# Last tile's first two quarters: ninth product left in PSUM, two planes added to it by TensorE, taken out by ScalarE; some steps placed elsewhere in the tile order

## Chip, cores and metric

One NeuronCore of a Trainium2 chip (trn2). The metric is device time in microseconds of one execution; of the kernel before there are three runs, with a median of 725.28 us (723.54 to 725.59).

## The reference, cut to what matters

Input x is 32 images of 64 channels, 56 by 56, float32. Two residual stages follow each other:

```
def _L0_conv_ref(x, ...):              # on _gn(x), 32 groups of 2 channels
    h = sign(sign(x));  h = depthwise 3x3 (h, sign(dw_weight), padding 1)
    h = bn(prelu(h));   h = sign(h)
    h = einsum('bchw,oc->bohw', h, sign(pw_weight))
    return bn(prelu(h)) + x
def _L1_conv_ref(x, W, b):             # on _gn(x)
    filters = einsum('bchw,oc->bohw', x, W) + b      # 9 filters a pixel
    return sum(3x3 patches of x * filters, over the 9 taps)
x = x + _L0_conv_ref(_gn(x), ...)
x = x + _L1_conv_ref(_gn(x), W, b)
```

The second stage makes, for each channel and pixel, nine filter values (one per tap k) from all 64 channels, multiplies each by the neighbour pixel of that tap and adds the nine products to x.

## The kernel before, in words

**Tiles.** A tile is two images, 128 partitions; there are 16 (t0 to t15). A tile has four quarters of 14 rows (784 columns), and a quarter nine units, one for each tap, so a tile has 36 units and the whole course 576. Tile 15 quarter 2 tap 3 is written 15/2:3 here.

**One unit.** TensorE (`unit`, line 482) makes the filter values of one tap and quarter in one of four PSUM slots (two banks each) from `q` and a copy of it with the image halves exchanged, `mirror`, which DMAs from SyncE's queue fill; eight float32 matmul records are one unit. VectorE (`product`, line 921, recorded at L939) adds the bias, multiplies by the shifted `q` and writes the product to plane k of `prod` (three buffers of nine planes). A unit needs a slot that is free: `slots_in_turn` (line 265) works out in Python which earlier use it follows, and `wait_slot` (line 450) waits for the end of that use.

**The sum of a quarter's nine products.** GpSimd lets a DMA add planes 0 to 2 to planes 3 to 5 (`fold`, L384). What follows depends on the quarter:
- quarters 1 to 3 of tiles 0 to 14 (`on_pool`): ScalarE adds the mean to plane 8 (`add_mean`); GpSimd adds planes 6 to 8 to 3 to 5 (`add_wide`, L402, 2352 columns), plane 5 to 3 (`add35`, L415), and planes 3 and 4 into `ob` (`final`, L426).
- kept quarters (`is_kept`: quarter 0 of every tile, and 1 to 3 of tile 15): the ninth product stays in its PSUM slot. VectorE adds it and the mean to plane 7 (`pair`, L953) and so frees the slot; GpSimd adds 7 to 6 (`add_early`, L393), 5 and 6 to 3 and 4 (`add_wide`, L408, 1568 columns), then `final`.
- tile 15 quarter 3: instead of GpSimd, TensorE adds planes 0 to 5 in a PSUM slot by matmuls with the identity (`add_to_last`, L520, after units 3:3, 3:4, 3:5 and 3:8), and VectorE adds planes 6 and 7 in `last_quarter` (L962, L966), whose result is the last that is stored.
- `in_banks` names quarters summed in a further way; `SUMMED` and `SUMMED_LAST` are empty, so none is. The code for it is there: after units k=2 and k=3 of the next quarter, TensorE adds plane 7 and plane 6 to the slot of the ninth product (`add_in_banks`, line 501, two float32 matmuls of 392 columns each), ScalarE adds the mean and writes plane 6 (`take_from_banks`, line 740), and GpSimd's `add_wide` and `final` follow as in a kept quarter. The slot is free when ScalarE has taken it.

VectorE's product k=3 of a quarter waits until the quarter three before it is in `ob` (`summed`, line 934), for its buffer is written there.

**The first stage** of a tile (its statistics, `signs`, four jobs of depthwise and pointwise matmuls, `x1_sum`) runs beside the units of the tiles before. A job is: depthwise on TensorE in three parts (L541), two sign activations on ScalarE (`conv_act`), pointwise on TensorE (L560), `relu_act` on ScalarE, `add_h` on TensorE (L573), `x1_sum` on VectorE (L913). Statistics pass through ScalarE, VectorE (`mean`, `var`, L790) and GpSimd (`rstd0`, `rstd1`, L369 and L371).

**The order.** Every engine walks one list of units from -76 on, and issues at each unit what `COURSE`, `EARLY` (tiles 0 to 2) and `PROLOGUE` (lines 996 to 1087) place there, in the order of its loop. A place is a unit counted from the tile's own first. These numbers set only the order on each engine; semaphores set the times. All activations of ScalarE are recorded at L601.

```
def in_banks(g):
    return g % QUARTERS in (SUMMED if g < (TILES - 1) * QUARTERS else SUMMED_LAST)
def is_kept(g):
    return not on_pool(g) and not in_banks(g)
```

Of the kernel before, what the change touches and what calls it, by code (L numbers as in the profile page):

```python
# [19 lines left out]
def preact_involution_kernel(nc, x, dw, a1, gam1, bet1, mu1, var1, pw, a2, gam2, bet2, mu2, var2, W, b, out):  # L20
# [23 lines left out]
    with ExitStack() as ctx:  # L44
# [153 lines left out]
        def in_banks(g):  # L198

            return g % QUARTERS in (SUMMED if g < (TILES - 1) * QUARTERS else SUMMED_LAST)  # L200

# [808 lines left out]
 'job3': -26,  # L1010
 'sum1': -16,
 'mean1': -15,
 'square1': -14,
 'var1': -11,
 'rstd1': -8,
 'q0': -11,
# [28 lines left out]
     'square0': -82,  # L1045
     'var0': -82,
     'rstd0': -82,
     'scales0': -78,
     'inv_z': -36,
     'ratio': -35,  # L1050
     'job0': -37,
     'job1': -29,
     'job2': -24,
     'job3': -18,
# [4 lines left out]
     'rstd1': -8,  # L1059
     'q0': -8,  # L1060
     'q1': -7,
     'inverse': -5},
 2: {'sum0': -62,
     'mean0': -59,
     'sign0': -58,
# [14 lines left out]
 'turn_w': -43,  # L1080
 'copy_w': -45,
 'signs_rest': -43,
 'square_0': -57,
 'square_1': -53,
 'square_2': -52,
 'square_3': -47,
# [14 lines left out]
LATE_ADD_DELAY = 22  # L1101
POOLED = 1, 2, 3
SUMMED = ()
SUMMED_LAST = ()
BANK_DELAY = 11
TAKE_DELAY = 13
DW_OVER = 4
# [25 lines left out]
```

## Time and profile before

| | |
|---|---|
| median of 3 runs | 725.28 us (723.54 to 725.59) |
| the profiled execution | 727.71 us, span 725.8 us |
| busy: GpSimd, VectorE, TensorE, ScalarE | 636.0, 659.6, 608.0, 499.9 us |
| mean granted TensorE clock | 0.980 of full speed |
| DMA | 142.10 MB, mean 196 GB/s |

PE is TensorE, PEld its weight loads, DVE VectorE, ACT ScalarE, POOL GpSimd, SP SyncE; SPq and the like are sequencers. Times are microseconds from the start of the span. A row of the timeline is: start, time to the end of the last of its instructions, engine, line, operation, output<-input, shapes, count, and in brackets the idle time ahead of it with what ended it. Successive instructions of an engine overlap a little in the records: a product lasts 1.03 us and the next starts 0.94 to 0.95 us after it. The clock of 1.00 is 2.4 GHz, of 0.50 it is 1.2 GHz.

### The profile page before, as it was taken

The numbers are of one execution on the slowest core, as the hardware profiler recorded it, in microseconds if no ns is written. First come the engines' busy times: TensorE is split into PE (matmuls) and PEld (weight loads), VectorE is DVE, ScalarE is ACT, GpSimd is POOL, SyncE is SP. The second block draws the span as 40 slices with busy tenths as digits, with TensorE's granted clock in tenths as the row PEclk, the third lists the DMA queues.
The fourth block names the chain that finished last, engine by engine and source line by source line (L and its number), as shares of the span: only waits on it lengthen the run. The fifth ranks groups of instructions, "written<-read, shape, count | busy, mean of one in ns | idle before, by whom it ended". The sixth has DMA issues, their size and how long they took to land.

```text
span 725.8 us, 18653 instructions
## 1 busy us (share of the span) xinstructions
PE 608.0 (84%) x8001; PEld 258.9 (36%) x8001; DVE 659.6 (91%) x984; ACT 499.9 (69%) x627; POOL 636.0 (88%) x330
## 2 busy tenths in 40 slices
PE   2649789889898988898898988888888889898777
PEld 1324333333334333343433333343333334342313
DVE  4939889999999999999999999999989999999986
ACT  6957896868778596868769696867849686735100
POOL 2003589999999999999999999999989999999997
PEclk9969999999999999999999999999999999999999
DMA  5246596998999899898989899898979987898974
GB/s 204 82 136 109 100 269 150 190 244 186 253 196 252 187 217 234 166 259 186 267 181 248 191 205 230 186 256 189 257 162 207 226 186 166 185 202 172 205 157 136
DMA packets 34279, 142.10 MB, mean 196 GB/s; under 512 B 3348, under 2 KB 11540, under 8 KB 32276
## 3 DMA queue, kind: packets, MB, share of 16 engines
q0 software_dynamic: 17232, 75.87, 58.7%
q1 hardware_dynamic: 16940, 65.03, 25.2%
q8 instruction: 63, 1.03, 0.5%
q14 instruction: 20, 0.16, 0.1%
q10 hardware_dynamic: 24, 0.00, 0.0%
HBM read 26.03 MB, written 25.69 MB: 71 GB/s over the span
## 4 chain that ended last, share of the span: by engine, by line
POOL 71%; issue 9%; DVE 9%; ACT 5%; PE 4%; DMA 1%; SPq 0%; POOLq 0%; DVEq 0%; ACTq 0%
POOL prod L402 29%; POOL ob L426 13%; POOL prod L415 11%; POOL prod L384 7%; POOL prod L408 7%; DVE prod L939 5%; POOL st L371 2%; PE tap_ps L498 2%; ACT unused L601 2%; PE tap_ps L520 1%; POOL st L369 1%; DVE xb L913 1%; DMA xb<-in_x_dram 1%; ACT ab L601 1%; ACT signs L601 1%
## 5 line engine op out<-in xcount | busy, mean ns | idle before, releaser
L498 PE MATMUL tap_ps<-q,w_t 64*64 64x392 f32 x2304 | 468.4, 504 | 57.7 <-DVE prod L939 31.4
L939 DVE SCALAR_TENSOR_TENSOR prod<-tap_ps,bias,q 128x784 f32<-128x784 f32 x493 | 486.0, 1025 | 32.7 <-PE tap_ps L498 21.3
L498 PE MATMUL tap_ps<-mirror,w_t 64*64 64x392 f32 x2304 | 462.9, 504 | 0.0
L498 PEld LDWEIGHTS tap_ps<-q,w_t 64*64 64x64 f32 x2304 | 154.9, 133 | 259.8 <-DVE prod L939 185.7
L402 POOL TENSOR_TENSOR prod<-prod 128x2352 f32<-128x2352 f32 x45 | 233.6, 5192 | 0.0
L601 ACT ACTIVATE ab<-tap_ps,col 128x784 bf16<-128x784 f32 x128 | 120.8, 995 | 57.0 <-PE tap_ps L541 56.3
L541 PE MATMUL tap_ps<-signs,dw_diag 64*64 64x392 bf16 x2304 | 135.2, 338 | 16.9 <-DVE prod L939 12.5
L498 PEld LDWEIGHTS tap_ps<-mirror,w_t 64*64 64x64 f32 x2304 | 139.3, 133 | 0.4 <-issue 0.4
L426 POOL TENSOR_TENSOR ob<-prod 128x784 f32<-128x784 f32 x63 | 133.0, 2111 | 4.3
L541 PEld LDWEIGHTS tap_ps<-signs,dw_diag 64*64 64x64 bf16 x2304 | 71.4, 109 | 106.6 <-issue 56.1
L384 POOL DMA_DIRECT2D prod<-prod x63 | 78.1, 1240 | 33.1 <-DVE prod L939 29.8
L415 POOL TENSOR_TENSOR prod<-prod 128x784 f32<-128x784 f32 x45 | 104.1, 2314 | 0.0
L601 ACT ACTIVATE unused<-xb,st 128x3136 bf16<-128x3136 f32 x31 | 91.5, 2953 | 0.5
L601 ACT ACTIVATE st<-st 128x1 f32<-128x1 f32 x176 | 36.4, 238 | 72.9 <-POOL st L371 62.0
L601 ACT ACTIVATE tap_ps<-tap_ps,col 128x784 f32<-128x784 f32 x64 | 62.1, 972 | 30.8 <-PE tap_ps L560 30.7
L408 POOL TENSOR_TENSOR prod<-prod 128x1568 f32<-128x1568 f32 x18 | 70.9, 3936 | 0.1
L913 DVE SCALAR_TENSOR_TENSOR xb<-tap_ps,st,xb 128x784 f32<-128x784 f32 x64 | 65.5, 1025 | 1.2 <-PE tap_ps L573 1.0
L939 DVE SCALAR_TENSOR_TENSOR prod<-tap_ps,st,q 128x784 f32<-128x784 f32 x64 | 65.6, 1024 | 0.0
L601 ACT ACTIVATE q<-xb,st 128x1568 f32<-128x1568 f32 x32 | 54.1, 1698 | 0.5
L601 ACT ACTIVATE signs<-xb,st 128x3136 bf16<-128x3136 f32 (+5 forms) x20 | 47.5, 2389 | 0.5
L601 ACT ACTIVATE prod<-prod,st 128x784 f32<-128x784 f32 x45 | 42.4, 941 | 3.0 <-DVE prod L939 3.0
L601 ACT ACTIVATE unused<-xb 128x3136 bf16<-128x3136 f32 (+1 forms) x16 | 42.3, 2646 | 1.4 <-DMA xb<-in_x_dram 1.4
(115 smaller groups left out, 333.4 us busy)
## 6 DMA issues: line engine op xcount, KB each, us to landing
prod<-prod POOLq DMA_DIRECT2D x63, 1176.0 KB, 10.3
out_dram<-ob SPq DMA_DIRECT2D x31, 784.0 KB, 5.9
xb<-in_x_dram SPq DMA_DIRECT2D x15, 1568.0 KB, 12.4
mirror<-q SPq DMA_DIRECT2D x64, 203.0 KB, 4.5
xb<-in_x_dram SPq DMA_DIRECT2D x2, 784.0 KB, 5.8
out_dram<-ob SPq DMA_DIRECT2D x2, 392.0 KB, 2.3
prod<-in_L_conv_W_dram SPq DMA_DIRECT2D x1, 288.0 KB
prod<-in_L_conv_pw_weight_dram SPq DMA_DIRECT2D x1, 32.0 KB
```

The costliest lines, as they stand in the source:

```text
L369: pool.tensor_scalar(s_(t, var), s_(t, own), s_(t, other), EPS * N_GROUP, ALU.add, ALU.add).then_inc(var_done, 1)
L371: pool.tensor_tensor(s_(t, power), s_(t, var), minus_half[:, 0:1], ALU.pow).then_inc(pow_done, 1)
L384: pool.dma_start(prod[:, g % BUFS, 3:6, :], prod[:, g % BUFS, 0:3, :], accum_op=ALU.add, max_dma_last_dim=6 * QP).then_inc(folded[g % BUFS ...
L402: pool.tensor_tensor(pr[:, 3:6, :], pr[:, 3:6, :], pr[:, 6:9, :], ALU.add).then_inc(summed_wide, 1)
L408: pool.tensor_tensor(pr[:, 3:5, :], pr[:, 3:5, :], pr[:, 5:7, :], ALU.add).then_inc(summed_wide, 1)
L415: pool.tensor_tensor(pr[3], pr[3], pr[5], ALU.add).then_inc(summed35, 1)
L426: pool.tensor_tensor(ob[:, qq, :], pr[3], pr[4], ALU.add).then_inc(summed, 1)
L498: mm = pe.matmul(rows3(tap_ps[to, slot, side, 0:CH]), w_t[own, k, :], moving, start=True, stop=True)
L541: mm = pe.matmul(rows3(banks[to, image, 0:CH]), dw_diag[own, k, own], signs[own, t.par, first:first + ROWS, dx:dx + WD], start=(k == 0), s ...
L601: return nc.scalar.activation(o, i, f, **kw)
L913: v.scalar_tensor_tensor(xj, tap_ps[:, slot, :, 0:CH], s_(t, RATIO), xj, ALU.mult, ALU.add, accum_out=sums[:, t.par, j:j + 1]).then_inc(x1 ...
L939: v.scalar_tensor_tensor(place.rearrange("p j (a b) -> p j a b", b=WD), psum.rearrange("p j (a b) -> p j a b", b=WD), s_(t, B4) if k == 4 ...
```

## The change

Quarters 0 and 1 of tile 15 are summed as `in_banks` has it, and no longer kept: their two `pair` steps and two `add_early` steps go; four additions of a plane on TensorE and two `take_from_banks` on ScalarE come. Eight places move: `square1` of tiles 2 to 15 from -14 to -12; of tile 1 `scales0` from -78 to -75, `ratio` from -35 to -36, `job0` from -37 to -39, `inverse` from -5 to -6; and in the prologue `square_0` from -57 to -58.

```diff
--- before.py
+++ after.py
@@ -1010,7 +1010,7 @@
  'job3': -26,
  'sum1': -16,
  'mean1': -15,
- 'square1': -14,
+ 'square1': -12,
  'var1': -11,
  'rstd1': -8,
  'q0': -11,
@@ -1045,10 +1045,10 @@
      'square0': -82,
      'var0': -82,
      'rstd0': -82,
-     'scales0': -78,
+     'scales0': -75,
      'inv_z': -36,
-     'ratio': -35,
-     'job0': -37,
+     'ratio': -36,
+     'job0': -39,
      'job1': -29,
      'job2': -24,
      'job3': -18,
@@ -1059,7 +1059,7 @@
      'rstd1': -8,
      'q0': -8,
      'q1': -7,
-     'inverse': -5},
+     'inverse': -6},
  2: {'sum0': -62,
      'mean0': -59,
      'sign0': -58,
@@ -1080,7 +1080,7 @@
  'turn_w': -43,
  'copy_w': -45,
  'signs_rest': -43,
- 'square_0': -57,
+ 'square_0': -58,
  'square_1': -53,
  'square_2': -52,
  'square_3': -47,
@@ -1101,7 +1101,7 @@
 LATE_ADD_DELAY = 22
 POOLED = 1, 2, 3
 SUMMED = ()
-SUMMED_LAST = ()
+SUMMED_LAST = 0, 1
 BANK_DELAY = 11
 TAKE_DELAY = 13
 DW_OVER = 4
```

## Rows read from the trace of the kernel before

**Rows 1.** The page, busy time, share of the span and instructions

```profile
PE 608.0 (84%) x8001; PEld 258.9 (36%) x8001; DVE 659.6 (91%) x984; ACT 499.9 (69%) x627; POOL 636.0 (88%) x330
```

**Rows 2.** The page, the chain that ended last, shares by engine

```profile
POOL 71%; issue 9%; DVE 9%; ACT 5%; PE 4%; DMA 1%; SPq 0%; POOLq 0%; DVEq 0%; ACTq 0%
```

**Rows 3.** The waits of GpSimd from 109 us to the end: total, times, longest

```profile
POOL prod L384 <- DVE prod L939: 3.4, 3, 2.6
```

**Rows 4.** The chain of waits from 46 to 58 us: start, us, what

```profile
47.60 0.98 PE tap_ps L541 x12
48.58 1.31 PE tap_ps L498 x8
```

**Rows 5.** The timeline of VectorE at tile 0's first units

```profile
47.73 1.03 DVE L939 SCALAR_TENSOR_TENSOR prod<-tap_ps,bias,q 128x784 f32<-128x784 f32 x1 [7.91 <-PE tap_ps L498]
48.68 0.15 DVE L899 RECIPROCAL st<-st 128x1 f32<-128x1 f32 x1
49.94 1.03 DVE L939 SCALAR_TENSOR_TENSOR prod<-tap_ps,bias,q 128x784 f32<-128x784 f32 x1 [1.11 <-PE tap_ps L498]
50.89 0.20 DVE L904 TENSOR_SCALAR st<-st,col 128x1 f32<-128x1 f32 x1
52.11 1.98 DVE L939 SCALAR_TENSOR_TENSOR prod<-tap_ps,bias,q 128x784 f32<-128x784 f32 x2 [1.01 <-PE tap_ps L498]
...
57.78 1.03 DVE L939 SCALAR_TENSOR_TENSOR prod<-tap_ps,bias,q 128x784 f32<-128x784 f32 x1
```

**Rows 6.** The timeline of ScalarE, tile 1's first job

```profile
50.91 1.90 ACT L601 ACTIVATE ab<-tap_ps,col 128x784 bf16<-128x784 f32 x2 [4.95 <-PE tap_ps L541]
54.47 0.98 ACT L601 ACTIVATE tap_ps<-tap_ps,col 128x784 f32<-128x784 f32 x1 [1.66 <-PE tap_ps L560]
```

**Rows 7.** The timeline of VectorE in the prologue: tile 0's first two x1 sums

```profile
24.98 1.03 DVE L913 SCALAR_TENSOR_TENSOR xb<-tap_ps,st,xb 128x784 f32<-128x784 f32 x1
...
27.50 1.03 DVE L913 SCALAR_TENSOR_TENSOR xb<-tap_ps,st,xb 128x784 f32<-128x784 f32 x1
```

**Rows 8.** The timeline of TensorE in the prologue: pointwise matmuls of tile 0's third job

```profile
27.96 0.36 PE L560 MATMUL tap_ps<-ab,pw_a 64*64 64x392 bf16 x4 [1.26 <-ACT ab L601]
```

**Rows 9.** The timeline of GpSimd, rstd0 of tile 3

```profile
109.23 0.30 POOL L369 TENSOR_SCALAR st<-st 128x1 f32<-128x1 f32 x1 [1.43 <-DVE st L790]
```

**Rows 10.** The timeline of GpSimd from 684 us to its end

```profile
684.63 2.31 POOL L415 TENSOR_TENSOR prod<-prod 128x784 f32<-128x784 f32 x1
687.09 1.85 POOL L426 TENSOR_TENSOR ob<-prod 128x784 f32<-128x784 f32 x1
...
694.79 2.33 POOL L415 TENSOR_TENSOR prod<-prod 128x784 f32<-128x784 f32 x1
696.60 2.32 POOL L393 TENSOR_TENSOR prod<-prod 128x784 f32<-128x784 f32 x1
698.41 2.30 POOL L426 TENSOR_TENSOR ob<-prod 128x784 f32<-128x784 f32 x1
...
719.70 1.83 POOL L426 TENSOR_TENSOR ob<-prod 128x784 f32<-128x784 f32 x1
```

**Rows 11.** The timeline of VectorE, tile 15 from its third quarter on

```profile
695.57 1.02 DVE L953 SCALAR_TENSOR_TENSOR prod<-tap_ps,st,prod 128x784 f32<-128x784 f32 x1
...
700.74 1.03 DVE L939 SCALAR_TENSOR_TENSOR prod<-tap_ps,bias,q 128x784 f32<-128x784 f32 x1 [2.27 <-POOL ob L426]
...
722.01 0.97 DVE L966 SCALAR_TENSOR_TENSOR ob<-tap_ps,prod 128x784 f32<-128x784 f32 x1
```

**Rows 12.** The timeline of TensorE, plane 0 of the last quarter

```profile
708.42 1.58 PE L520 MATMUL tap_ps<-prod,ident_f 128*128 128x392 f32 x4
```

**Rows 13.** Windows of TensorE: length, busy (count), granted clock, DMA share, GB/s

```profile
46.00:51.50 5.50, 5.49 (x48) 0.50 0.87 327
...
676.00:680.00 4.00, 4.00 (x33) 0.57 1.06 187
680.00:700.00 20.00, 16.76 (x165) 1.00 0.82 175
```

## The prediction

> **What bounds the kernel now.** I read the busy times first, then the chain of waits, then the timelines at both ends. VectorE is busy longest, GpSimd a little less [rows 1], so shares alone do not name the bound. The chain that ended last does: GpSimd holds 71% of it [rows 2], and from 109 us to the end GpSimd waited only 3.4 us for VectorE's products, 2.6 us of it at once [rows 3]. In the middle GpSimd's own list of additions sets the pace. A change can pay in three ways: fewer GpSimd steps on the path, an earlier moment at which GpSimd becomes saturated, or a shorter end after its last step that anyone waits for. This change leaves tiles 0 to 14 as they are between, so only the start and the last tile count.
>
> **Places that change no order.** I put the places into every engine's list by hand. `square1` of tiles 2 to 15 moves past nothing: ScalarE has no step between unit -14, where the relu of a later tile's first job stands ahead of it either way, and unit -12. `scales0` of tile 1 passes nothing either. Both cost and bring 0. SyncE's and GpSimd's lists change by no move, so no DMA passes another.
>
> **`inverse` and `ratio` of tile 1.** `inverse` goes ahead of one product, and the small ScalarE step behind it goes ahead of the two sign activations of tile 2's first job. That delays them by some 0.3 us, and the relu of that job stands behind another tile's full-width sum anyway: 0 taken. If the cover is gone it costs 0.3. `ratio` (0.20 us) now comes ahead of the second product, where VectorE waited 1.11 us [rows 5].
>
> **`square_0`** goes ahead of tile 0's first x1 sum. The two sums start 2.52 us apart, of which a sum holds about 1.0 [rows 7], so the piece is 1.5 to 1.6 us and the first sum ends near 27.5 instead of 26.0. TensorE's pointwise for the third job needs that slot, but started only at 27.96, when ScalarE's activations let it [rows 8]. Cover 0.45 us: 0 taken; the gain is at most the 0.1 us by which VectorE stood ready, the loss 0.1.
>
> **`job0` of tile 1, two units earlier.** This is the one move with weight. Two of its three depthwise parts stood between TensorE's first three units; now all three run in the long pause before those units, while the copy of `q` is under way. TensorE runs at half clock there: granted 0.50 in the 5.5 us from 46.0 [rows 13], the 1.2 GHz level, and a part lasts 0.98 us where a unit lasts 1.31 [rows 4]. VectorE waited 1.11 us for the second unit and 1.01 us for the third [rows 5], 2.12 in all; that is what can be won.
> - Second product: 49.94 - 0.98 = 48.96. VectorE ends the first at 48.68 and has 0.15 + 0.20 us of small steps, so it starts at about 49.0.
> - Third: 1.31 later at TensorE's pace, 50.3 instead of 52.11. Waits about 0.3.
> - Fourth: again a unit at low clock, 51.6; waits about 0.35.
> - The pointwise matmuls now stand behind the fourth unit. Their input is early: ScalarE had stood idle 4.95 us before these activations [rows 6] and would end them near 47.9. The relu (0.98 us) then holds TensorE before the fifth or sixth unit. I give 0.15 us for this at VectorE.
> - The first x1 sum of tile 1 moves ahead of product 5: same length, other place.
>
> The eight steps from 47.73 to 57.78 had 2.12 us of waits; now 0.8 us. The product that started at 57.78 starts at 56.45: **gain 1.3 us**. Bounds: 0 (what was won is given back to the relu wait) and 2.1 (all waits). Does it reach GpSimd? Behind it the order is the old one on all engines, and the chain to 109 us consists of VectorE, ScalarE, TensorE and GpSimd steps that all start from this point; the last time that GpSimd waits in it is 109.23, for a statistic of VectorE [rows 9]. So all of it moves to the front, and GpSimd's saturated stretch starts 1.3 us earlier.
>
> **The last tile.** GpSimd's list near the end was: add35 of 14/3 at 694.79, `add_early` of 15/0 at 696.60, final of 14/3 at 698.41, done at 700.7 [rows 10]. VectorE's product 15/2:3 waited 2.27 us for exactly this final and started at 700.74 [rows 11]. Without `add_early` the final comes straight behind add35. It needs its result, though, so it does not start 1.81 us earlier: the pair at 684.63 and 687.09 shows what happens without a step between them, 2.46 us from start to start and 1.85 us for the final [rows 10]. So it starts at 697.25, ends at 699.10, and VectorE starts at 699.12 instead of 700.74: **gain 1.6 us**. Bounds: 1.4 (a long final) to 1.8 (the full step).
>
> The two `pair` steps cost VectorE 0.95 us each, but give nothing: one stood ahead of 15/1:3, which already started as the final before it ended (687.09 + 1.85 = 688.94 [rows 10]), the other (695.57) ahead of this wait. They become waiting time, and that is the cover for what TensorE gets.
>
> **What is added.** Four planes on TensorE, each two float32 matmuls over 128 rows; the same kind lasts 1.58 us [rows 12], so 3.2 us a quarter. They stand behind units 15/1:2 and 1:3, and 2:2 and 2:3; what queues behind them are the next units, and VectorE waits for those. In 15/1: the pair at 695.57 [rows 11] stands two steps of 0.945 behind the ninth product of its quarter, and a quarter with its pair is ten steps, 9.45; so the ninth product of 15/0 ends near 694.6 - 9.45 = 685.2. Plane 7 then runs to 686.8, unit 1:3 (0.65, half of 1.31) to 687.5, plane 6 to 689.0; unit 1:4 is ready some 1.0 later, near 690.0, against 689.9 when VectorE wants it: 0.1 us late. In 15/2 VectorE stands before 2:3 anyway. It would reach it at 697.5 and may start at 699.1, so up to 1.6 us of lateness is hidden. The ninth product's slot stays taken until ScalarE is through, in my count at 690.0 and 699.5; units 1:8 and 2:8 want it, later. ScalarE is idle there; an activation of 784 columns out of PSUM lasts 0.98 us [rows 6]. GpSimd's `add_wide` of both quarters wants the result only after 698. Taken: 0; bounds 0 and 0.5 of loss. The second missing `add_early` lets GpSimd end early, but its last final (719.70) was already ahead of VectorE's last step at 722.01 [rows 10, 11]. The fold DMA of 15/2 then becomes what GpSimd waits for, still before that. From 15/2:3 on the path is as before: products, the pair of 15/2, then TensorE's six planes, then two VectorE sums and the store. It just comes 1.6 us earlier.
>
> **The sum.** 1.3 + 1.6 = 2.9 us from the profiled execution's 727.71 (span 725.8): 724.8 and 722.9. That execution is 2.4 us above the median; the single 2.6 us wait [rows 3] may be why, and another execution need not have it. On the median: 725.28 - 2.9 = **722.4 us**. What a measurement of this kernel can tell from no change is about 0.3%, 2.2 us: faster means below 723.1.
>
> **Rivals.**
> - *Only the end pays.* TensorE's order at the start turns the won waits into waits for the relu, or for a clock that stays at the low level longer. For it: pointwise and relu are now closer to VectorE's needs. Against: ScalarE stands idle there [rows 6]. Time: 725.28 - 1.6 = 723.7, no change by the bound. Chance 0.21.
> - *Only the start pays.* The late TensorE additions use up the 1.6 us of cover and the gain behind it. Time: 725.28 - 1.3 = 724.0. Chance 0.09.
> - *Nothing reaches the end*, 725.3: both of these. Chance 0.05.
> - *Slower: the clock falls during the additions.* Place: units 15/1:2 to 15/3:0, with one slot fewer and so more and shorter bursts on TensorE. In the window from 676 to 680 the granted clock was 0.57 after a pause [rows 13]. If it stays at 1.2 GHz, half the time at that level is lost: a stretch of 4 us loses 2 us, which the cover nearly holds. To end slower by 0.3% the loss must exceed 1.6 + 2.9 + 2.2 = 6.7 us, so the low level must last more than 13 us; over the 19.4 us of the two quarters (685.2 to 704.6) it would lose 9.7, 8.1 behind the cover, for 730.5. Against: the clock was 1.00 from 680 to 700, where TensorE waits for VectorE all the time [rows 13]. Chance of over 0.3% slower, with all smaller causes: 0.06. The Trainium skill (TensorE: Matmul & The Clock Gate, section "A second HAM failure mode: psum-queue depth-cycling") states that short idle gaps between groups of matmuls, as PSUM buffers are cycled, can make the clock fall back again and again. By that rule this rival happens. The trace does not agree so far: 1.00 in the very stretch with such gaps.
>
> **The numbers.** The forecast of both gains has 0.59; it gives 722.4, within 720.8 to 723.6 by its bounds. The range for 8 in 10 goes on to the cases with one gain and to none, and downward to a start that wins 2.1 and an execution as low as the lowest shown (1.7 under the median): 720.5 to 725.3. Faster by over 0.3%: 0.6, nearly all of the forecast and the lucky part of the one-gain cases; within 0.3%: 0.34; slower: 0.06.
>
> **What would show it.** Right: the second product follows the first by about 1.3 us and the third by another 1.3; ScalarE's activations of tile 1's first job start near 46.0; GpSimd's wait at 109.23 comes near 107.9. In the last tile no L393 stands between L415 and L426; the wait before 15/2:3 is for GpSimd and 1.6 us long or less; four additions (L507) of about 1.5 us lie in quarters 1 and 2, and from 15/2:3 to the end the distance is the old one. Wrong: VectorE waits for TensorE for over 1.6 us in 15/1 or 15/2; or the first saturated step of GpSimd comes where it came before; or VectorE is released in time, and the last store comes late by another wait, of GpSimd for the fold.

## The result, and the profile after

The changed kernel takes 722.65 us (median of 20 runs, 721.11 to 725.56), the one before 725.29 us (20 runs). The ratio is 0.9964, with a 95% interval of 0.9955 to 0.9974: 2.6 us less. The forecast was 722.4.

The profiled execution has a span of 720.7 us against 725.8, so 5.1 us less, twice what the runs show. Where it fell off, from GpSimd's and VectorE's rows: up to the statistic of tile 3 at GpSimd (it starts at 106.97 and not at 109.23) 2.26 us; from there to add35 of 14/3, which took 585.56 us before and 584.29 now, 1.27 us; and from add35 to the start of the last VectorE step, 27.22 us before and 25.62 now, 1.60 us. The middle part is no work of the change: the same stretch took 582.4 to 583.7 us in nine other profiles and 585.6 in a tenth, so both of these executions lost time there. The first part is partly such an accident too.

The page after, busy times and the shares of the chain. VectorE is busy 2.0 us less, about two `pair` steps, and GpSimd 3.2 us less, somewhat under two `add_early` steps of 1.8 us. TensorE's mean granted clock is 0.987 (0.980 before), and the shares moved by 2% of the span at most:

```profile
PE 609.0 (85%) x8017; PEld 258.6 (36%) x8017; DVE 657.6 (91%) x982; ACT 501.9 (70%) x629; POOL 632.8 (88%) x328
...
POOL 73%; issue 9%; DVE 8%; ACT 5%; PE 2%; DMA 2%; SPq 0%; POOLq 0%; DVEq 0%; ACTq 0%
```

The timeline of VectorE at tile 0's first units, to be read against [rows 5]. The second product follows straight behind the first and two small steps, and there is no wait in brackets up to the eighth product, which starts at 55.52 (53.63 plus two steps) instead of 57.78:

```profile
47.56 1.03 DVE L939 SCALAR_TENSOR_TENSOR prod<-tap_ps,bias,q 128x784 f32<-128x784 f32 x1 [7.91 <-PE tap_ps L498]
48.52 0.15 DVE L899 RECIPROCAL st<-st 128x1 f32<-128x1 f32 x1
48.70 0.21 DVE L904 TENSOR_SCALAR st<-st,col 128x1 f32<-128x1 f32 x1
48.83 2.99 DVE L939 SCALAR_TENSOR_TENSOR prod<-tap_ps,bias,q 128x784 f32<-128x784 f32 x3
51.74 1.03 DVE L939 SCALAR_TENSOR_TENSOR prod<-tap_ps,st,q 128x784 f32<-128x784 f32 x1
52.68 1.03 DVE L913 SCALAR_TENSOR_TENSOR xb<-tap_ps,st,xb 128x784 f32<-128x784 f32 x1
...
53.63 2.91 DVE L939 SCALAR_TENSOR_TENSOR prod<-tap_ps,bias,q 128x784 f32<-128x784 f32 x3
```

The timeline of ScalarE for tile 1's first job: the activations that came at 50.91 [rows 6] now start at 45.71, and the relu waits for TensorE 3.24 us.

```profile
45.71 1.88 ACT L601 ACTIVATE ab<-tap_ps,col 128x784 bf16<-128x784 f32 x2
50.83 0.98 ACT L601 ACTIVATE tap_ps<-tap_ps,col 128x784 f32<-128x784 f32 x1 [3.24 <-PE tap_ps L560]
```

The timeline of GpSimd, the statistic of tile 3 [rows 9], 2.26 us earlier, with the same wait ahead of it:

```profile
106.97 0.30 POOL L369 TENSOR_SCALAR st<-st 128x1 f32<-128x1 f32 x1 [1.42 <-DVE st L790]
```

The timeline of GpSimd in the last tile. Between add35 of 14/3 and its final there is no L393 any more. The final starts 2.47 us behind add35 and lasts 1.84, as the pair of rows for 14/2 had it [rows 10]:

```profile
691.26 2.33 POOL L415 TENSOR_TENSOR prod<-prod 128x784 f32<-128x784 f32 x1
693.73 1.84 POOL L426 TENSOR_TENSOR ob<-prod 128x784 f32<-128x784 f32 x1
695.54 3.53 POOL L408 TENSOR_TENSOR prod<-prod 128x1568 f32<-128x1568 f32 x1
...
712.78 1.84 POOL L426 TENSOR_TENSOR ob<-prod 128x784 f32<-128x784 f32 x1
```

The timeline of VectorE there. The waits for GpSimd before 15/1:3 and 15/2:3 are in brackets. The product at 686.59 (15/1:4) starts 0.2 us later than the one before it allows: this is the only delay of VectorE by TensorE's additions that the rows show. From 15/2:3 (695.61) to the last step (716.88) it is 21.27 us, as before (700.74 to 722.01 [rows 11]):

```profile
685.43 1.03 DVE L939 SCALAR_TENSOR_TENSOR prod<-tap_ps,bias,q 128x784 f32<-128x784 f32 x1 [0.88 <-POOL ob L426]
686.59 1.03 DVE L939 SCALAR_TENSOR_TENSOR prod<-tap_ps,st,q 128x784 f32<-128x784 f32 x1
...
695.61 1.03 DVE L939 SCALAR_TENSOR_TENSOR prod<-tap_ps,bias,q 128x784 f32<-128x784 f32 x1 [1.39 <-POOL ob L426]
...
715.86 0.98 DVE L962 SCALAR_TENSOR_TENSOR tap_ps<-tap_ps,prod 128x784 f32<-128x784 f32 x1 [1.44 <-PE tap_ps L520]
716.88 0.97 DVE L966 SCALAR_TENSOR_TENSOR ob<-tap_ps,prod 128x784 f32<-128x784 f32 x1
```

The timelines of TensorE (one quarter's additions of planes 7 and 6) and of ScalarE (its two takes), then windows of TensorE (length, busy, granted clock, DMA share, GB/s). A plane lasts 1.58 us as predicted; the clock is 1.00, which is 2.4 GHz, from 680 on, but TensorE is busy 19.77 of 20 us where it was 16.76 [rows 13]:

```profile
681.79 1.58 PE L507 MATMUL tap_ps<-prod,ident_f 128*128 128x392 f32 x4
...
684.12 1.58 PE L507 MATMUL tap_ps<-prod,ident_f 128*128 128x392 f32 x4
```

```profile
685.74 0.92 ACT L601 ACTIVATE prod<-tap_ps,st 128x784 f32<-128x784 f32 x1 [13.70 <-PE tap_ps L507]
695.41 0.92 ACT L601 ACTIVATE prod<-tap_ps,st 128x784 f32<-128x784 f32 x1 [8.75 <-PE tap_ps L507]
```

```profile
671.00:680.00 9.00, 8.74 (x84) 0.83 1.01 229
680.00:700.00 20.00, 19.77 (x165) 1.00 0.81 165
```

### The profile page after: what moved, and what is told of

It is laid out like the page before. It is cut to its first block, busy times and chain, and to the rows that moved or that the text cites. A ratio compares the mean times of both kernels' runs of the same rounds, so it can differ in the third digit from the quotient of the medians.

```text
span 720.7 us, 18683 instructions
## 1 busy us (share of the span) xinstructions
PE 609.0 (85%) x8017; PEld 258.6 (36%) x8017; DVE 657.6 (91%) x982; ACT 501.9 (70%) x629; POOL 632.8 (88%) x328
## 4 chain that ended last, share of the span: by engine, by line
POOL 73%; issue 9%; DVE 8%; ACT 5%; PE 2%; DMA 2%; SPq 0%; POOLq 0%; DVEq 0%; ACTq 0%
POOL prod L402 29%; POOL ob L426 13%; POOL prod L415 11%; POOL prod L408 9%; POOL prod L384 7%; DVE prod L939 4%; POOL st L371 2%; ACT unused L601 2%; POOL st L369 1%; PE tap_ps L541 1%; DVE xb L913 1%; DMA xb<-in_x_dram 1%; PE tap_ps L498 1%; ACT ab L601 1%; ACT q L601 1%
## 5 line engine op out<-in xcount | busy, mean ns | idle before, releaser
L601 ACT ACTIVATE ab<-tap_ps,col 128x784 bf16<-128x784 f32 x128 | 120.8, 995 | 50.9 <-PE tap_ps L541 50.3
L541 PE MATMUL tap_ps<-signs,dw_diag 64*64 64x392 bf16 x2304 | 133.1, 335 | 17.0 <-DVE prod L939 12.5
```

The costliest lines, as they stand in the source:

```text
L541: mm = pe.matmul(rows3(banks[to, image, 0:CH]), dw_diag[own, k, own], signs[own, t.par, first:first + ROWS, dx:dx + WD], start=(k == 0), s ...
L601: return nc.scalar.activation(o, i, f, **kw)
```

## The experiments

The theory that the runs test: the change consists of two independent gains. `job0` of tile 1 frees TensorE's first units (1.3 us); taking quarter 0's `add_early` from between add35 and final of 14/3 frees product 15/2:3 (1.6 us). Everything else is hidden or nothing. All ratios are to the kernel before, run beside the experiment.

| kernel | ratio (95% interval) | statistic of tile 3 at GpSimd | add35 of 14/3 to last VectorE step |
|---|---|---|---|
| changed | 0.9964 (0.9955 to 0.9974) | 106.97 | 25.62 |
| e1_places | 0.998 (0.9971 to 0.9989) | 107.78 | 27.22 |
| e2_banks | 0.9979 (0.997 to 0.9988) | 108.99 | 25.61 |
| e3_job0 | 0.9982 (0.9971 to 0.9994) | 107.74 | 27.20 |
| e4_before_again | 1.0009 (0.9997 to 1.0021) | 108.98 | 27.22 |
| e5_bank0 | 0.9955 (0.9942 to 0.9968) | 107.89 | 25.64 |
| e6_bank1 | 0.9976 (0.9966 to 0.9985) | 107.76 | 27.20 |
| e7_no_job0 | 0.9971 (0.9959 to 0.9982) | 109.03 | 25.61 |
| e8_after_again | 0.9965 (0.9952 to 0.9979) | 108.30 | 25.60 |

**The places alone** (e1_places), the changed kernel with

```diff
-SUMMED_LAST = 0, 1
+SUMMED_LAST = ()
```

> All eight moved places, but tile 15 summed as before. Theory (the two halves of the change are independent and add up): GpSimd's step for the statistic of tile 3 starts 1.3 to 2.3 us earlier than 109.2, the last tile keeps its 27.2 us from add35 of 14/3 to the start of the last VectorE step, and the time falls by 1.0 to 1.3 us (ratio near 0.998). Rival (the start is given back before the end, only the end pays): ratio 1.000. Second rival (the start is worth all that its profile shows): 2.3 us, ratio 0.997.

The ratio was 0.998, 1.5 us. The timeline of VectorE at tile 0's first units shows the case that the prediction counted on, with TensorE's clock low until 51.6: three waits of 0.25 to 0.27 us, 0.78 in all, where the prediction had 0.8.

```profile
47.41 1.03 DVE L939 SCALAR_TENSOR_TENSOR prod<-tap_ps,bias,q 128x784 f32<-128x784 f32 x1 [7.92 <-PE tap_ps L498]
...
48.68 1.02 DVE L939 SCALAR_TENSOR_TENSOR prod<-tap_ps,bias,q 128x784 f32<-128x784 f32 x1
49.95 1.03 DVE L939 SCALAR_TENSOR_TENSOR prod<-tap_ps,bias,q 128x784 f32<-128x784 f32 x1 [0.25 <-PE tap_ps L498]
51.26 1.03 DVE L939 SCALAR_TENSOR_TENSOR prod<-tap_ps,bias,q 128x784 f32<-128x784 f32 x1 [0.27 <-PE tap_ps L498]
52.55 1.03 DVE L939 SCALAR_TENSOR_TENSOR prod<-tap_ps,st,q 128x784 f32<-128x784 f32 x1 [0.26 <-PE tap_ps L498]
```

**The last tile alone** (e2_banks), the kernel before with

```diff
-SUMMED_LAST = ()
+SUMMED_LAST = 0, 1
```

> Only the last tile's two quarters are summed in PSUM, every place as before. Theory: from add35 of 14/3 to the start of the last VectorE step 25.6 us instead of 27.2, the time falls by 1.6 us (ratio 0.9978). Rival (the additions eat the cover at the places of before): 0 to 1 us, ratio above 0.9985.

Ratio 0.9979, 1.5 us, and 25.61 us in the end stretch. The two halves add up: 0.998 times 0.9979 is 0.9959, against 0.9964 measured together.

**One move of eight** (e3_job0), the kernel before with

```diff
-     'job0': -37,
+     'job0': -39,
```

> Of all moves only job0 of tile 1. Theory: this move carries the start; the second and third product of tile 0 wait 0 to 0.4 us instead of 1.1 and 1.0, and its gain is that of all eight places within 0.3 us. Rival (the smaller moves matter as much): less than half of the gain of all places.

Ratio 0.9982 and the statistic at 107.74, as with all eight places (107.78).

**The kernel before, again** (e4_before_again), no edit.

> The kernel before, unchanged, to learn how far two executions of one program differ in their profiles: ratio 1.000. If the 2.6 us wait for a late copy of q near 531 us is an accident of one execution, it is missing here and the span is near 723.5; if it belongs to the kernel it is here again, near 725.8. The return of TensorE's clock after 46 us, at 51.4 there, may come at another time, 49 to 52.

The span was 723.3 us, not 725.8. From the kept quarter's `add_wide` of tile 11 to that of tile 12, where the first profile had 43.95 us with the 2.6 us wait for a late copy in it, it was 41.28: the wait is not there in every execution. But it is not a single accident either. Ahead of unit 11/2:0, which needs the second copy of tile 11's `mirror`, TensorE waited for this copy in eleven of the fourteen profiles, by 0.2 to 2.5 us; GpSimd was held up by it for 2.63 us in the first profile, 2.14 us in e11 (43.50 us for the stretch) and 0.64 us in the first profile of the changed kernel. Part of the start was an accident of the first profile too. The first product came 1.2 us later than in [rows 5], yet the eighth 0.25 us earlier:

```profile
48.92 1.03 DVE L939 SCALAR_TENSOR_TENSOR prod<-tap_ps,bias,q 128x784 f32<-128x784 f32 x1 [7.90 <-PE tap_ps L498]
...
50.70 1.03 DVE L939 SCALAR_TENSOR_TENSOR prod<-tap_ps,bias,q 128x784 f32<-128x784 f32 x1 [0.67 <-PE tap_ps L498]
...
51.86 1.98 DVE L939 SCALAR_TENSOR_TENSOR prod<-tap_ps,bias,q 128x784 f32<-128x784 f32 x2
...
57.53 1.03 DVE L939 SCALAR_TENSOR_TENSOR prod<-tap_ps,bias,q 128x784 f32<-128x784 f32 x1
```

**Quarter 0 or quarter 1** (e5_bank0, e6_bank1), the changed kernel with

```diff
-SUMMED_LAST = 0, 1
+SUMMED_LAST = (0,)     # e5_bank0;  (1,) in e6_bank1
```

> The changed kernel, but only quarter 0 of tile 15 is summed in PSUM; quarter 1 is kept, with its pair and add_early. Theory (what pays is that no add_early stands between add35 and final of 14/3, and that is quarter 0's): from add35 of 14/3 to the start of the last VectorE step 25.6 us, as in the changed kernel; ratio near 0.996. Rival (each quarter pays half, by a pair step and an add_early each): 26.4 us, ratio 0.997.

> The changed kernel, but only quarter 1 of tile 15 is summed in PSUM. Theory: nothing of the end's gain is left, 27.2 us from add35 of 14/3 to the start of the last VectorE step, VectorE waits 2.3 us before 15/2:3; with the start's gain ratio near 0.998. Rival (each quarter pays half): 26.4 us, ratio 0.997.

Quarter 0 alone has the whole 1.6 us (25.64), quarter 1 alone has nothing (27.20). In the timeline of VectorE, the row of product 15/2:3. With only quarter 1 summed in PSUM:

```profile
697.13 1.03 DVE L939 SCALAR_TENSOR_TENSOR prod<-tap_ps,bias,q 128x784 f32<-128x784 f32 x1 [3.19 <-POOL ob L426]
```

With only quarter 0:

```profile
695.45 1.03 DVE L939 SCALAR_TENSOR_TENSOR prod<-tap_ps,bias,q 128x784 f32<-128x784 f32 x1 [0.47 <-POOL ob L426]
```

In e6 VectorE saved the `pair` of quarter 1, stood before the same final and waited 3.19 us, 0.92 us more than before [rows 11]. In e5 it made the `pair` of quarter 1 and waited 0.47 instead of 1.39: that step is free. e5 does with two fewer additions on TensorE what the changed kernel does. It was not shown to be faster: 0.9955 against 0.9965 for the changed kernel on the same chip, with intervals that overlap.

**All but `job0`** (e7_no_job0), the changed kernel with

```diff
-     'job0': -39,
+     'job0': -37,
```

> The changed kernel with job0 of tile 1 at its old place; seven places and the last tile stay changed. Theory: the start's gain goes but for 0.1 to 0.2 us of square_0; second and third product wait about 1.1 and 0.6 to 1.0 again; statistic of tile 3 at GpSimd near 109.0; ratio near 0.9977. Rival (the other moves carry part of it): statistic at 108.3 or earlier, ratio 0.997.

The statistic was at 109.03, where the kernel before has 109.23 and 108.98. So the other seven moves bring nothing that the profile shows at this point. The ratio 0.9971 is that of e2_banks (0.9979) within the intervals, but that of the changed kernel (0.9964, and 0.9965 beside it) as well: the timed runs of this experiment do not tell whether `job0` is worth 1.3 us here. That rests on e1 and e3 against the kernel before, and on the profiles.

**The changed kernel, again** (e8_after_again), no edit.

> The changed kernel again, for the spread of its profile. Theory (when TensorE's clock comes back after 46 us is an accident of the execution, and it came early, near 49.2, in the first profile): with the clock back near 51.4 the third to fifth product wait some 0.8 us in all, as with all places moved and nothing else, and the statistic of tile 3 is at GpSimd near 107.8 instead of 107.0; end stretch 25.6 us; ratio 0.9964. Rival (the changed order brings the clock back early): no waits again, 107.0.

The statistic came at 108.30, not at 107.0, but the waits were gone here too, so neither branch of the expectation holds as written: the first unit itself started late (47.1), and the clock was back at 50.3. Where the kernel before started as late (47.0 in e7, which has the old place of `job0`, and 47.2 in e4), the statistic came at 109.03 and 108.98. So with such a start the move gained 0.7 us.

**More quarters in PSUM** (e9_bank_143, e12_bank_142): quarter 3 of tile 14 too, or quarters 2 and 3.

```diff
-return g % QUARTERS in POOLED and g < (TILES - 1) * QUARTERS
+return g % QUARTERS in POOLED and g < (TILES - 1) * QUARTERS - 1      # - 2 in e12
...
-return g % QUARTERS in (SUMMED if g < (TILES - 1) * QUARTERS else SUMMED_LAST)
+return (TILES - 1) * QUARTERS - 1 <= g < (TILES - 1) * QUARTERS + 2   # - 2 in e12
```

> The changed kernel, with quarter 3 of tile 14 summed in PSUM as well. Theory (VectorE's wait before 15/2:3, 1.39 us, hangs on GpSimd's steps for 14/3 alone): GpSimd's work for 14/3 falls by some 3.5 us, that wait is gone, and from the start of the final of 14/2 to the last VectorE step 31.9 us instead of 33.3; ratio 0.9945. Rival (TensorE has no room for four more matmuls at tile 15's first units, where its clock is low): 33.3 us or more, ratio 0.9964 or worse.

> As e9, with quarter 2 of tile 14 in PSUM too. Theory: the 0.88 us wait before 15/1:3 goes as well; from add35 of 14/1 to the last VectorE step 44.7 us instead of 46.9; ratio 0.9935. Rival (TensorE becomes what VectorE waits for, for its additions cannot be hidden while it is behind already): no better than e9, VectorE waits for TensorE over 1.5 us in 14/3 or 15/0.

The theory failed in both. e9: ratio 1.0005 (0.9993 to 1.0016), e12: 0.9976 (0.9968 to 0.9985); both lose against the changed kernel. The wait for GpSimd before 15/2:3 is gone in e9. But the additions for 14/3 now stand behind tile 15's first units, where VectorE waited 2.0 us for TensorE in the changed kernel already. The timeline of VectorE in e9 (four waits for TensorE, 4.7 us) and of GpSimd, which waits 3.87 us for VectorE's products before it can issue the fold of 15/0:

```profile
672.46 1.98 DVE L939 SCALAR_TENSOR_TENSOR prod<-tap_ps,bias,q 128x784 f32<-128x784 f32 x2 [1.14 <-PE tap_ps L498]
674.69 1.03 DVE L939 SCALAR_TENSOR_TENSOR prod<-tap_ps,bias,q 128x784 f32<-128x784 f32 x1 [0.25 <-PE tap_ps L498]
677.74 1.03 DVE L939 SCALAR_TENSOR_TENSOR prod<-tap_ps,bias,q 128x784 f32<-128x784 f32 x1 [2.01 <-PE tap_ps L498]
680.08 1.03 DVE L939 SCALAR_TENSOR_TENSOR prod<-tap_ps,st,q 128x784 f32<-128x784 f32 x1 [1.30 <-PE tap_ps L498]
...
719.74 0.97 DVE L966 SCALAR_TENSOR_TENSOR ob<-tap_ps,prod 128x784 f32<-128x784 f32 x1
```

```profile
674.43 5.17 POOL L402 TENSOR_TENSOR prod<-prod 128x2352 f32<-128x2352 f32 x1
683.47 1.21 POOL L384 DMA_DIRECT2D prod<-prod  x1 [3.87 <-DVE prod L939]
...
686.70 1.85 POOL L426 TENSOR_TENSOR ob<-prod 128x784 f32<-128x784 f32 x1
```

That fold had waited 0.96 us in the changed kernel:

```profile
680.32 1.21 POOL L384 DMA_DIRECT2D prod<-prod  x1 [0.96 <-DVE prod L939]
```

From that `add_wide` (674.43) to the last VectorE step it is 45.31 us, and 42.71 in the changed kernel (674.17 to 716.88): 2.6 us slower; the ratios differ by 3.0 us. The stretch that the expectation named, from the final of 14/2 (686.70) on, took 33.0 us, neither the 31.9 of the theory nor the 33.3 of the rival: the time is lost ahead of it, at tile 15's first units.

In e12 VectorE waits for TensorE 2.0 us in 15/0, as the rival has it, but the kernel is faster than e9, which the rival has not:

```profile
676.14 1.03 DVE L939 SCALAR_TENSOR_TENSOR prod<-tap_ps,bias,q 128x784 f32<-128x784 f32 x1 [0.71 <-PE tap_ps L498]
678.47 1.03 DVE L939 SCALAR_TENSOR_TENSOR prod<-tap_ps,st,q 128x784 f32<-128x784 f32 x1 [1.30 <-PE tap_ps L498]
```

From add35 of 14/1 to the last VectorE step it is 47.28 us in e12, 49.54 in e9 and 46.94 in the changed kernel. Why e12 loses less than e9 stays open.

**Quarter 2 of the last tile too** (e10_bank2), `SUMMED_LAST = 0, 1, 2`.

> The changed kernel with quarter 2 of tile 15 in PSUM too. Theory (additions are free only under a wait of VectorE; behind 15/2:3 there is none, and TensorE's own six planes set the end): from 15/2:3 to the last VectorE step 23 to 24.5 us instead of 21.3; ratio 0.999 to 1.001. Rival (a pair and an add_early less pay here as well): 21.3 or less, ratio 0.996 or better.

Ratio 0.9986 (0.9978 to 0.9995); from 15/2:3 to the last VectorE step 23.05 us instead of 21.27. The timeline of VectorE shows the first new wait, for TensorE:

```profile
695.02 1.04 DVE L939 SCALAR_TENSOR_TENSOR prod<-tap_ps,bias,q 128x784 f32<-128x784 f32 x1 [1.41 <-POOL ob L426]
...
706.95 1.03 DVE L939 SCALAR_TENSOR_TENSOR prod<-tap_ps,st,q 128x784 f32<-128x784 f32 x1 [2.42 <-PE tap_ps L498]
...
718.07 0.97 DVE L966 SCALAR_TENSOR_TENSOR ob<-tap_ps,prod 128x784 f32<-128x784 f32 x1
```

**More additions** (e11_three_sevens), the changed kernel with plane 7 added three times:

```diff
-                for half in range(2):
+                for half in [0, 1] * (3 if k == 7 else 1):
```

> The changed kernel, with plane 7 of both quarters added three times instead of once, so that these two quarters of the output hold it thrice: 3.2 us more of TensorE a quarter. Theory (the cover is 0.9 us before 15/1:3 and 1.4 us before 15/2:3, and TensorE is busy 19.8 of the 20 us from 680): the waits for GpSimd go, and the end comes 3 to 4.5 us later than in the changed kernel; ratio 1.001 to 1.003. Rival (TensorE's additions are hidden whatever their number): ratio 0.9964.

Ratio 1.0026 (1.0013 to 1.0039), 4.5 us over the changed kernel. In the timeline of VectorE, both waits for GpSimd have become waits for TensorE:

```profile
688.34 1.03 DVE L939 SCALAR_TENSOR_TENSOR prod<-tap_ps,bias,q 128x784 f32<-128x784 f32 x1 [2.41 <-PE tap_ps L498]
690.60 1.03 DVE L939 SCALAR_TENSOR_TENSOR prod<-tap_ps,st,q 128x784 f32<-128x784 f32 x1 [1.23 <-PE tap_ps L498]
...
700.64 1.03 DVE L939 SCALAR_TENSOR_TENSOR prod<-tap_ps,bias,q 128x784 f32<-128x784 f32 x1 [2.41 <-PE tap_ps L498]
702.90 1.03 DVE L939 SCALAR_TENSOR_TENSOR prod<-tap_ps,st,q 128x784 f32<-128x784 f32 x1 [1.23 <-PE tap_ps L498]
...
723.23 0.97 DVE L966 SCALAR_TENSOR_TENSOR ob<-tap_ps,prod 128x784 f32<-128x784 f32 x1
```

Three additions of a plane in a row last 4.22 us where one lasts 1.58, so TensorE has 5.3 us more to do, and 5.0 of them came through (final of 14/2 to the last step: 38.30 against 33.33 us), more than the 3 to 4.5 us expected. The 0.88 us that VectorE still waits for GpSimd before 15/1:3 in the changed kernel is no spare cover, for the product behind it already waits 0.2 us for TensorE. The changed kernel sits at the edge of its cover.

## Why the prediction was right, point by point

- **The bound.** Right for the middle. The kept `add_wide` steps of successive tiles from 1 to 13 are 41.2 to 41.6 us apart in every profile, but for five stretches in which GpSimd had waited for VectorE (41.7 to 44.0). The prediction leaves out that the path does not stay on GpSimd to the end: in the chain of both kernels it goes over to ScalarE, VectorE and TensorE's first units of tile 15, and comes back at the fold of 15/0, for which GpSimd waited 0.54 us before and 0.96 after. That is where e9 lost its time. The gain of the start came through nevertheless: 1.5 us (e1) and 1.3 us (e3) in the timed runs.
- **`job0`, 1.3 us.** Right in mechanism, and in size on the average of executions. Over ten profiles with the move the statistic of tile 3 comes at 107.70 on average (106.97 to 108.30), over four without it at 109.06 (108.98 to 109.23): 1.36 us. What the prediction took as fixed is not: that TensorE's clock comes back near 51.3. In the fourteen profiles it was back to the full level between 49.0 and 51.9; over the 5.5 us from 46.0 the granted clock was 0.69 in the first profile after, against 0.50 [rows 13]. When it is back early, the 0.8 us of waits shrink to none, as in the first profile after, but those of the kernel before shrink too (0.67 us in e4). Single pairs of profiles show 0.7 to 2.3 us, so it is partly luck that the size was met so closely.
- **The other places, 0.** Right within what a profile tells. The gain of up to 0.1 us from `square_0` I could not separate.
- **The last tile, 1.6 us.** Right to 0.02: add35 of 14/3 to the end 27.22 before, 25.60 to 25.64 in the changed kernel, its repeat, e2, e5 and e7, all of which sum quarter 0 in PSUM and neither quarter 2 nor a plane more. The term that mattered was the 2.46 us from the start of add35 to that of a final that needs its result; taking the missing step's 1.81 us would have been wrong by 0.2.
- **The additions, 0 to 0.5.** They cost 0.2 us at 15/1:4 (0.1 predicted), given back in the wait before 15/2:3. The Trainium skill's rule on short gaps (TensorE: Matmul & The Clock Gate, "A second HAM failure mode: psum-queue depth-cycling"), the slower rival, was not borne out here: granted clock 1.00 from 680 to 700.
- **GpSimd waits for the fold of 15/2.** This did not happen: its last `add_wide` at 708.68 follows with no wait. It did where GpSimd became earlier still, or the fold later (0.88 us in e10, 0.65 in e11, 0.89 in e12). It was off the path.
- **The sum.** 2.9 us predicted, 2.6 measured with an interval of 1.9 to 3.3 us (0.0026 to 0.0045 of 725.3). That the first profile was 2.4 us above its median because of one late copy was a guess; the repeat's span of 723.3 us supports it. Two sums on the range do not come out of the prediction's own terms: the bounds of its terms (1.4 to 1.8 for the end, 0 to 2.1 for the start, 0 to 0.5 of loss) give 721.4 to 724.4 us, not 720.8 to 723.6; and a start that wins 2.1 in an execution 1.7 under the median gives 719.9, not 720.5. The measured time lies well inside either.

## What to carry to other kernels

When two engines hand a buffer to each other, look for the one step on the path between the last input and the release, not for the busiest engine: of eight moves and two quarters, one move and one quarter carried all of the change that these runs can tell. Ask also what hides work that is put on a third engine: here TensorE's 6.3 us of additions lay under 2.3 us in which VectorE waits for GpSimd (0.88 and 1.39) and in time in which TensorE had been idle (busy 16.76 of 20 us before, 19.77 after). One more quarter summed there, the one before or the one after, lost 2.6 and 1.8 us. And compare one profile with one profile only stretch by stretch, with a repeat of each: here the two spans differed by 5.1 us, for a change worth 2.6.

## What was unexpected in the hardware

The moment at which TensorE's clock returned to 2.4 GHz after the pause of 9.3 to 11.4 us before tile 0's first unit did not follow the start of the work. First unit and return were at 46.0 and 51.9, 45.9 and 49.6, 45.7 and 51.6, 46.1 and 51.6, 47.2 and 50.1, 46.6 and 50.6, 46.7 and 50.1, 47.0 and 51.0, 47.1 and 50.3, 46.0 and 51.1, 46.3 and 49.0, 46.9 and 50.7, 46.5 and 50.3, 45.7 and 51.4 us in the fourteen profiles (the return read off as the first mirror matmuls that last 0.55 us or less instead of 0.86). So a start 1.2 us late could cost nothing in the end, as in the second profile of the kernel before.

The chain of the page of the changed kernel ends over the store of 15/2 and then L966. L966 waits only for stores of earlier tiles, and its row starts right behind L962, which waited 1.44 us for TensorE; the end is set by TensorE's planes, as before. What delays that copy of tile 11's `q`, by different times in different executions, stays open.
